# Shared expert's down-projection in rounded split products, two chunks behind the up-projections

## The edit

The product of the ups is written over SiLU's result `sil`, then rounded to `hidden_high`, and `sil` minus that goes rounded to `hidden_low`. The down weights are loaded raw and split into `shw2_high` and a rest that lies in two places (`shw2_low`, `shw2_low_end`). The down of a chunk is twelve rounded matmuls of 192 columns (four groups of rows times high x high, high x rest, rest x high). It runs two chunks behind the ups, across the tiles' borders. In the first two tiles GpSimd does the product and the subtraction, ScalarE the rounding between; in the others VectorE does all three. The rows are turned straight from `H2X`; the copies to `shx` are gone. The weight split adds three VectorE operations (one in the second feed-forward, two behind it), and for memory LATE is 5.

```diff
@@ -210,11 +210,11 @@
...
-        LATE = 4
+        LATE = 5
         VW = 2 * DH + 2
...
-        SHW = (NE - LATE) * EW
+        SHW = 12 * EW
         H2 = SHW + 8 * SI + SC * D
...
         CONSTS = MEM - 1400
@@ -316,32 +319,35 @@
...
         shs = work.rounded("shared_split", 8 * SI, s=4, g=2)
-        shw2 = work(SC * D, c=SC)
-        raw_shared = Region(H2, SHWORK)(4 * SI, s=2)
+        shw2_high = work.rounded("shared_down_high", SC * D, c=SC)
+        work = Region(H2, SHWORK)
+        raw_shared = work(4 * SI, s=2)
+        raw_down = work(SC * D, c=SC)
         H2X = Region(H2, SHWORK)(NB * ROW, b=NB)
...
         sx = work.rounded("rows_split", 2 * 3 * TT, b=2, s=3)
-        shx = work(BPT * D, j=BPT)
         sil = work(2 * TT, b=2)
-        gg = work(2 * TT, b=2)
+        hidden_high = work.rounded("shared_inner_high", 2 * TT, b=2)
         zo = work(BPT * D, j=BPT)
-        behind_rows = work(4 * ET, t=ET)
-        gates, gates2, tokens = work(ET), work(ET), work(ET)
+        shw2_low = work.rounded("shared_down_low", W2_SPLIT * D, c=W2_SPLIT)
+        eg = Region(work.at - W2_SPLIT * D, work.at)(2 * MI, b=2)
+        gates, tokens = work(ET), work(ET)
         need_f, need = work(ET), work(ET).bitcast(I32)
...
         up3 = work(TT)
-
+        late_rows = Region(work.at - TT, CONSTS)
+        behind_rows = late_rows(4 * ET, t=ET)
+        gates2 = late_rows(ET)
         ex_high = Region(work.at - TT, CONSTS).rounded("ex_x_high", 2 * 2 * P, b=2, k=2)
...
         ew = [work.rounded("ex_weights0", 2 * 3 * MI, s=2)]
-        esil, eg = work(2 * MI, b=2), work(2 * MI, b=2)
-        work = Region(SHWORK, SHWORK + 6 * TT + BPT * D + 4 * TT)
+        ex_low = work.rounded("ex_x_low", 2 * 2 * P, b=2, k=2)
+        esil = work(2 * MI, b=2)
+        work = Region(SHWORK, SHWORK + 6 * TT + 4 * TT)
         ew.append(work.rounded("ex_weights1", 2 * 3 * MI, s=2))
         assert work.at == SHWORK + 6 * TT
-        ex_low = work.rounded("ex_x_low", 2 * 2 * P, b=2, k=2)
-        work.at = SHWORK + 6 * TT + BPT * D
         egT = work(2 * MI, b=2)
...
         egate = work(2)
@@ -625,7 +632,7 @@
...
                         .then_inc(shared_in, 16)
-            sp.dma_start(shw2, d["shared"][:, 3 * SI:]).then_inc(shared_in, 16)
+            sp.dma_start(raw_down, d["shared"][:, 3 * SI:]).then_inc(shared_in, 16)
             def rows_in(row, b):
@@ -1059,11 +1066,12 @@
...
             def sh_turn(t, b):
-                pe.wait_ge(s_x.sem, s_x.done(t))
+                pe.wait_ge(g_norm.sem, g_norm.done(t))
                 pe.wait_ge(s_xt.sem, s_xt.done(t - 1))
                 for j in range(BPT):
-                    pe.transpose(PS[:, 0, P * j:P * j + P], shx[:, j, 0:DM], ident)
-                    tr = pe.transpose(PS[0:DT, 1, P * j:P * j + P], shx[:, j, DM:D], ident)
+                    row = H2X[:, BPT * t + j, :]
+                    pe.transpose(PS[:, 0, P * j:P * j + P], row[:, 0:DM], ident)
+                    tr = pe.transpose(PS[0:DT, 1, P * j:P * j + P], row[:, DM:D], ident)
                 tr.then_inc(s_tr.sem, 1)
             pe.wait_ge(pm_high, 2)
@@ -1111,7 +1119,7 @@
...
                     pe.wait_ge(s_xt.sem, s_xt.done(t))
-                pe.wait_ge(s_gg.sem, s_gg.recycled(n))
+                pe.wait_ge(s_pr.sem, s_pr.recycled(n))
                 for g in range(2):
                     for i, (w, x) in enumerate(((0, 0), (0, 1), (1, 0), (2, 2), (3, 2))):
@@ -1119,16 +1127,21 @@
...
-            def sh_down(t, m):
-                n = SC * t + m
+            def sh_down(n):
+                t, m = divmod(n, SC)
+                high = shw2_high[:, m, :]
+                low = shw2_low[:, m, :] if m < W2_SPLIT else shw2_low_end[:, m - W2_SPLIT, :]
                 pe.wait_ge(s_gg.sem, s_gg.done(n))
-                if m == 0:
+                if m == 0 and t == SECOND:
+                    pe.wait_ge(first_down, 1)
+                elif m == 0:
                     pe.wait_ge(s_z.sem, s_z.done(t - 1))
                 for j in range(BPT):
-
-                    mm = pe.matmul(PS[:, 6 + j // 2, D * (j % 2):D * (j % 2) + D], gg[:, m % 2, P * j:P * j + P],
-                                   shw2[:, m, :], start=m == 0 and j % 2 == 0, stop=m == SC - 1,
-                                   skip_group_check=True)
+                    a = slice(P * j, P * j + P)
+                    for i, (inner, w) in enumerate(((hidden_high, high), (hidden_high, low), (hidden_low, high))):
+                        mm = pe.matmul(PS[:, 6 + j // 2, D * (j % 2):D * (j % 2) + D], inner[:, n % 2, a], w,
+                                       start=m == 0 and j % 2 == 0 and i == 0, stop=m == SC - 1 and i == 2,
+                                       skip_group_check=True)
                 mm.then_inc(s_dn.sem, 1)
             def ex_turn(j):
@@ -1138,18 +1151,24 @@
...
+            DOWN = 2
+
             def sh_tile(t, b, more):
-                sh_up(t, b, 0)
-                for m in range(1, SC):
+                for m in range(SC):
+                    n = SC * t + m
                     if t is FIRST and m == 1:
...
                     sh_up(t, b, m)
+                    if t is FIRST and m == 1:
+                        grp_turn_rows(last)
                     if t is FIRST and m == 2:
...
                         grp_logits(last)
-                    sh_down(t, m - 1)
-                    if t is FIRST and m == 1:
-                        grp_turn_rows(last)
+                    if t == last and m == SC - 1:
+                        pe.wait_ge(s_xt.sem, s_xt.done(last))
+                        ex_turn(EX_FIRST)
+                    if n >= DOWN:
+                        sh_down(n - DOWN)
                     if t is SECOND and m == 3:
...
                     if t is FIRST and m == SC // 2 + 1:
@@ -1158,15 +1177,13 @@
...
                         sh_turn(t + 1, 1 - b)
-                if t == last:
-                    pe.wait_ge(s_xt.sem, s_xt.done(last))
-                    ex_turn(EX_FIRST)
-                sh_down(t, SC - 1)
             pe.wait_ge(shared_in, 96)
-            pe.wait_ge(sh_split, 8)
+            pe.wait_ge(sh_split, 11)
             for t in range(NT):
                 sh_tile(t, t % 2, t < last)
+            for n in range(SC * NT - DOWN, SC * NT):
+                sh_down(n)
             def ex_main(j, b, g):
@@ -1235,7 +1252,7 @@
...
             for s in (em_xt, ffs[0]["gelu"], ffs[1]["gelu"], w_exp, w_et, w_o, g_qk, g_exp, g_lexp, g_gtc, g_wtc, g_norm, g_ht,
-                      s_x, s_xt, s_silu, e_xt, e_silu, e_htc, e_w):
+                      s_xt, s_silu, e_xt, e_silu, e_htc, e_w):
                 s.start(act)
...
             for dst, name in ((wff1, "ff1_w"), (wff2, "ff2_w"), (wqkv, "qkv_w"), (wproj, "proj_w"),
@@ -1434,10 +1451,6 @@
...
-            def sh_rows(t):
-                act.wait_ge(s_tr.sem, s_tr.done(t - 1))
-                act.copy(shx, H2X[:, bass.ds(t * BPT, BPT), 0:D]).then_inc(s_x.sem, 1)
-
             def sh_turned(t, b):
...
                 act.copy(sx[:, b, 0, :], PS[:, 0, :]).then_inc(s_xt.sem, 1)
@@ -1465,8 +1478,6 @@
...
                     grp_exp_logits(t + 1)
-                if t == last - 1:
-                    sh_rows(0)
@@ -1491,7 +1502,7 @@
...
                         act.wait_ge(s_up.sem, s_up.done(n))
-                        act.wait_ge(s_gg.sem, s_gg.done(n - 1))
+                        act.wait_ge(s_pr.sem, s_pr.done(n - 1))
                         act.copy(up3, PS[:, 3 + 2 * (m % 2), :])
...
                     act.activation(sil[:, m % 2, :], PS[:, 2 + 2 * (m % 2), :], ACT.Silu).then_inc(s_silu.sem, 1)
@@ -1502,14 +1513,16 @@
...
                         act.activation(R[1], R[0], ACT.Exp).then_inc(r_exp, 1)
-                    if m == SC // 2 - 1 and more:
-                        sh_rows(t + 1)
+                    if t is SECOND and m == 1:
+                        act.wait_ge(s_dn.sem, s_dn.done(SC - 1))
+                        act.copy(zo[:, 0:2, :], two(6))
+                        act.copy(zo[:, 2:4, :], two(7)).then_inc(first_down, 1)
                     if more and m == sh_turn_at(t):
                         sh_turned(t + 1, 1 - b)
-                if t is FIRST:
-                    act.wait_ge(s_dn.sem, s_dn.done(SC - 1))
-                    act.copy(zo[:, 0:2, :], two(6))
-                    act.copy(zo[:, 2:4, :], two(7)).then_inc(first_down, 1)
+                    if t <= SECOND:
+                        act.wait_ge(s_pr.sem, s_pr.done(n))
+                        act.wait_ge(s_dn.sem, s_dn.recycled(n))
+                        act.copy(hidden_high[:, m % 2, :], sil[:, m % 2, :]).then_inc(s_hi.sem, 1)
...
                 sh_tile_act(t, t % 2, t < last)
@@ -1567,7 +1580,7 @@
...
             for s in (em_raw, em_norm, ffs[0]["out"], ffs[1]["out"], ffs[0]["half"], ffs[1]["half"], ffs[0]["low"], ffs[1]["low"], *w_drain, w_mx, w_sub, w_rs, w_norm, g_vg,
```

(60 more changed lines are left out.)

## What the kernel has to compute

```python
z = jax.nn.silu(xf @ sw1.T) * (xf @ sw3.T) @ sw2.T      # xf (4096, 192), inner width 1024
return (y + z).reshape(Bb, Ss, D)                       # y: top 2 of 16 experts, inner width 512
h = _layernorm(h + ffn(h))
```

## Baseline

| | |
|---|---|
| median time of 3 runs | 1280.14 us |
| the profiled execution's own time, and its span | 1281.54 us, 1279.7 us |
| mean granted TensorE clock | 0.972 of full speed |
| TensorE matmul busy | 1192.9 us (93%) |
| VectorE, ScalarE, GpSimd busy | 752.5 us, 606.5 us, 551.7 us |
| shared stage, 642 to 882 us of the span: TensorE busy | 236.22 us of 240.00, clock 1.00 |
| transfers of an expert's weights | 16 of 1,152 KB, 9.4 us from issue to landing |

### Profiler output for the unedited kernel

The page is one execution under the profiler, slowest core; times in us unless marked ns, Lnnn a source line. Parts: engine busy times, 40 slices in busy tenths (PEclk is TensorE's granted clock), DMA queues, the critical chain, the costliest instruction groups (busy, mean ns, idle before and its releaser), DMA issues.

```text
span 1279.7 us, 23726 instructions
## 1 busy us (share of the span) xinstructions
PE 1192.9 (93%) x7582; PEld 971.1 (76%) x7582; DVE 752.5 (59%) x1658; ACT 606.5 (47%) x994; POOL 551.7 (43%) x413
## 2 busy tenths in 40 slices
PE   5989999899999999999889999999899999999980
PEld 5987888666666888888778888887677777777760
DVE  2692555666674665767635322233677777777755
ACT  0124555455555555544453222223566666666643
POOL 0443335587883336132034676000466555654530
PEclk9997999999999999999899999999999999999995
DMA  9491000000003000000000645413333333333326
GB/s 296 159 276 55 1 1 1 1 1 2 0 1 92 1 1 1 2 1 1 1 1 13 226 169 157 134 56 151 67 54 52 51 54 51 53 53 51 54 26 200
DMA packets 68787, 82.16 MB, mean 64 GB/s; under 512 B 17088, under 2 KB 62944, under 8 KB 65632
## 3 DMA queue, kind: packets, MB, share of 16 engines
q1 hardware_dynamic: 51600, 63.34, 16.1%
q0 software_dynamic: 14624, 14.36, 7.5%
q10 hardware_dynamic: 2480, 3.30, 1.0%
HBM read 52.46 MB, written 28.51 MB: 63 GB/s over the span
## 4 chain that ended last, share of the span: by engine, by line
PE 60%; DMA 7%; issue 6%; DVE 6%; POOL 2%; ACT 1%; DVEq 0%; POOLq 0%; ACTq 0%
PE PS L1118 10%; PE PS L1209 7%; DMA acc_rows<-mem 6%; PE PS L1129 6%; PE PS L749 4%; PE PS L1193 4%; PE PS L761 3%; PE PS L1183 2%; PE PS L1186 2%; PE PS L1182 2%; PE PS L1202 2%; PE PS L784 2%; PE PS L833 2%; PE PS L764 2%; PE PS L812 2%
## 5 line engine op out<-in xcount | busy, mean ns | idle before, releaser
L2334 POOL DMA_INDIRECT acc_rows<-mem x79 | 186.7, 2363 | 266.3 <-DMA acc_rows<-mem 153.2
L1118 PE MATMUL PS<-rows_split,shared_split 128*128 128x512 f32 x640 | 162.3, 402 | 0.0
L2011 DVE TENSOR_TENSOR ex_weights<-mem,ex_weights 128x1536 fp32r<-128x1536 f32 x79 | 139.0, 1759 | 30.9 <-ACT ex_weights L1479 30.9
L1658 DVE TENSOR_TENSOR ff_inner<-mem,ff_inner 128x512 fp32r<-128x512 f32 x96 | 79.1, 824 | 107.2 <-ACT ff_inner L1305 107.1
L1118 PEld LDWEIGHTS PS<-rows_split,shared_split 128*128 128x128 f32 x640 | 118.4, 188 | 21.6
L749 PE MATMUL PS<-x_split,ff_split 128*128 128x512 f32 x480 | 130.0, 401 | 1.2 <-issue 1.2
L1209 PE MATMUL PS<-mem 128*128 x632 | 123.8, 339 | 0.8 <-ACT mem L1521 0.8
L1479 ACT CAST ex_weights<-mem 128x1536 fp32r x79 | 116.7, 1477 | 14.7 <-issue 4.5
L1209 PEld LDWEIGHTS PS<-mem 128*128 128x128 f32 x632 | 100.5, 189 | 29.3 <-issue 29.3
L1300 ACT ACTIVATE mem<-PS,mem 128x512 f32<-128x512 f32 x96 | 66.2, 690 | 96.7 <-PE PS L749 93.7
L749 PEld LDWEIGHTS PS<-x_split,ff_split 128*128 128x128 f32 x480 | 90.9, 191 | 23.2 <-issue 1.8
(11 more groups left out here) (317 smaller groups left out, 2495.0 us busy)
## 6 DMA issues: line engine op xcount, KB each, us to landing
mem<-in_experts SPq DMA_DIRECT2D x16, 1152.0 KB, 9.4
mem<-in_patches SPq DMA_DIRECT2D x7, 1536.0 KB, 7.5
sorted_rows<-mem SPq DMA_DIRECT2D x1, 7742.0 KB, 32.0
mem<-sorted_rows SPq DMA_DIRECT2D x79, 96.0 KB, 1.9
mem<-acc_rows SPq DMA_DIRECT2D x8, 384.0 KB, 6.5
out_dram<-mem SPq DMA_DIRECT2D x8, 384.0 KB, 2.6
acc_rows<-mem SPq DMA_DIRECT2D x7, 384.0 KB, 3.5
mem<-sorted_rows SPq DMA_DIRECT2D x79, 32.0 KB, 2.3
```

The source lines that it names most:

```text
L1118: mm = pe.matmul(PS[:, 2 + 2 * (m % 2) + g, :], shs[:, w, g, P * m:P * m + P], sx[:, b, x, :], start=i == 0, stop=i == 4)
L1658: dve.tensor_tensor(inner[:, 1, :], s["hid"][:, n % 2, :], plain(inner[:, 0, :]), ALU.subtract)\
L2011: dve.tensor_tensor(ew[b][:, 1, :], mem[:, bass.ds(w, 3 * MI)], plain(ew[b][:, 0, :]), ALU.subtract)\
L2334: pool.indirect_dma_start(ACC, bass.IndirectOffsetOnAxis(ap=tokidx[:, b:b + 1], axis=0), ey[:, b, :], None, compute_op=ALU.add).then_inc(e ...
```

## Expected

The prediction took TensorE to set the shared expert's time. Its terms, +6, -5, +4, +1.5, +2 and 0 us, were summed to +8 us, giving 1288 us, range 1273 to 1306.

## On the chip

Change in run time: +0.95%.

The change made the kernel slower: 1293.61 us (median of 4 runs, 1290.49 to 1295.91) against 1280.6 us, ratio 1.0095 with a 95% interval of 1.0076 to 1.0113, some 12 us. The profiled execution took 1290.49 us, span 1288.7 us. TensorE's busy time rose from 1192.9 to 1199.9 us, VectorE's from 752.5 to 815.5 us, GpSimd's from 551.7 to 572.3 us.

The account below looks back on a forecast made before the run.

Parts of the forecast that it names:

- Term 1: Shared expert's down on TensorE: twelve rounded matmuls at 0.104 us, 1.25 us a chunk against 1.16, +6 us in 64 chunks.
- Term 2: Shared expert: running two chunks behind removes TensorE's 5.1 us of waiting for GpSimd's product, -5 us.
- Term 3: First two tiles: GpSimd and ScalarE take about 3.5 us a chunk, so ScalarE's other work is no longer hidden, +4 us.
- Term 4: Between feed-forward and group stage: VectorE subtracts the low down weights, +1.5 us.
- Term 5: Late weight loading: a fifth late expert of 1,152 KB delays the first expert rows, +2 us.
- The long tail: Shared down: rounded matmuls under 256 columns need f32's passes, 3.84 us a chunk, about 1445 us; chance one in five.
- The other tail: Shared down: rounded matmuls stream at 0.09 us, 1.08 us a chunk, -6 us; with the removed wait 1273 us.
- the copies of rows on ScalarE: Row copies taken from ScalarE: claimed to have been hidden before, so removing them changes 0 us.

## Afterwards

### Why the prediction was right in direction and range, and wrong in its parts

The forecast was 1288 us, 8 us slower, with a range of 1273 to 1306. The kernel took 1293.6 us, ratio 1.0095, and 1293.4 us beside another set of runs of the kernel before: 11 to 13 us slower. That the sum of the forecast came near is in part luck: it held 6 us for a cost of about 3, had 4 us and 1.5 us for costs that did not appear, and had nothing for the largest single one, 5.3 us of a stalled routing.

**The main cause is the rounded down-projection.** With it alone undone, and the lag of two chunks, the rows turned in place and the fifth late expert kept, the kernel took 1282.73 us, 1.0005 of the kernel before, and the shared stage fell from 254.0 to 245.9 us. It cost in two ways. First, twelve rounded matmuls of 192 columns take TensorE no less time than the eight f32 instructions did: a chunk took 3.62 us against 3.58. In the later tiles the first ups of two tiles are 30.12 us apart against 29.75 in the kernel with the f32 down; that is 0.37 us a tile, about 3 us in eight. Second, its extra subtraction on GpSimd held up VectorE's routing, and TensorE waited 3.48 us for it and then took 1.79 us longer over the counting steps at half clock: 5.3 us. The two together are 8.2 us, against 8.1 us measured.

**Term 1, the down costs +6 us on TensorE: right in sign, too large.** The forecast took 0.104 us a matmul and 1.25 us for twelve against 1.16, and ups unchanged at 2.42. The 0.104 us lay below both of its rows, at most 0.13 us for 256 columns and 0.12 us for f32 instructions of 16. The matmuls start every 0.11 us and take 1.32 us, which alone would be +10 us in 64 chunks, but the ups in front of them now stand at 2.30 us: in these traces the first up starts 0.03 us after the last f32 instruction, and 0.11 us after the last rounded matmul. The whole chunk, +0.04 us, is what can be trusted, so two errors partly cancelled. The streamed columns do not set the pace: with 128 of the 192 columns the twelve took 1.29 us, the whole chunk 3.66 us, and that kernel's time was 1290.99 us. The Trainium skill, TensorE: Matmul & The Clock Gate, section LDWEIGHTS (loading the stationary operand), gives a load as columns / 1.2 ns, by estimate 107 ns for 128 columns; the measured 0.11 us agrees. An estimate from that figure is 12 x 0.107 = 1.28 us, still no less than the f32 down. No run changed the size of the stationary operand. Where more columns stream, splitting in three can win: at 512 columns the ups' rounded matmuls start every 0.23 us, so three are an estimated 0.70 us, against 0.86 us for the two instructions of one f32 product in the counting steps.

**Term 2, running two chunks behind gives back 5 us: right, but 2.7 us.** TensorE's 5.1 us of waiting for the product are gone. Yet the kernel with the f32 down and the lag has a shared stage of 245.9 us against 248.6. Two things took from the gain, and the forecast has neither. In the first tile TensorE has no down to do yet and waits 2.1 us, which it did not before, for ScalarE to normalise the last group's rows. And each of the later tiles is 29.75 us against 29.52 before: the down of a new tile now comes soon after the sum of the tile before is taken out of the same banks, and its chunk runs some 0.2 us longer. That reading of the 0.2 us comes from the timelines alone.

**Term 3, ScalarE's extra work in the first two tiles becomes visible, +4 us: the step that failed.** The size was near, 4 us against 5.3, and the mechanism was wrong, so that is luck. TensorE never waited for the inner activations there; the chain over GpSimd and ScalarE (1.24, 0.62 and 1.38 us) fitted into 3.62 us. What the sum never asked was what VectorE, which does the routing in the same stretch, loses to a GpSimd that is busier. Routing operations with two tensor inputs rose from 0.69 and 0.93 us to 1.10 and 1.31 us while reductions, with one input, stayed at 0.69. With GpSimd's subtraction cut from 512 to 16 columns, and VectorE's program untouched, they were back at 0.72 and 0.89 us, the wait vanished, the profiled shared stage lost 4.1 us and the time was 1285.5 us. The Trainium skill, SBUF — State Buffer, section Who interferes with whom, says that a VectorE instruction with two SBUF inputs contends with a GpSimd instruction that reads SBUF, and that a reduction does not; the trace agrees on both, 1.31 us against 0.69 us. Putting the counting matmuls two chunks later removed the wait at that place, but TensorE then waited 2.1 us for the next thing VectorE makes behind the chain and ran at half clock for 3.4 us behind it, and the profiled stage was only 0.6 us shorter: the chain's length is what counts and not where TensorE meets its end.

**Term 4, the weight subtractions on VectorE, +1.5 us: they cost nothing.** From the first group matmul to the first up it is 124.1 us against 124.2, and the group stage began 0.5 us later. VectorE had slack there.

**Term 5, the fifth late expert, +2 us: right in sign, but about 3 us, and for another reason.** Alone on the kernel before it gave 1284.53 against 1281.63 us, ratio 1.0025 (1.0006 to 1.0045), with an expert stage 2.7 us longer. The expert stage grew by 3.6 us in the kernel after. The forecast said that the first expert rows would come late. In the traces the thing that comes late is the store of the last tile's sums, 16.0 us from issue to landing instead of 13.3 beside one more expert's weights: GpSimd may not add to those rows before it has landed, and VectorE and then TensorE wait for GpSimd. TensorE's wait grew from 4.57 to 7.21 us, and the stretch at half clock behind it from 3.3 to 5.3 us. That chain is read from the traces; no run took the store away from the late weights.

**The long tail**, as many passes for a rounded matmul under 256 columns as for an f32 one, 12 x 0.32 us a chunk and 1445 us, did not come: the starts are 0.11 us apart. The other tail, matmuls at 0.09 us, failed on the same number. Its sum does not come out either: 0.08 us less in 64 chunks is 5 us and not 6, and 1280 - 5 - 5 is 1270 us, or about 1278 us with the other terms of the forecast, and not 1273. That the copies of rows on ScalarE were hidden was right: without them nothing got shorter that the stages show.

### What to carry to other kernels

Cost a split product of few columns by the number of its matmuls, not by the columns it streams: at 192 columns three rounded products did not beat one f32 product. Before giving GpSimd one more operation, look at what VectorE does in the same stretch and how many of its operations read two tensors from SBUF, above all if a chain of them ends in something TensorE needs. And a wait on TensorE can cost more than its length: behind the waits of 3.5, 4.6 and 7.2 us the work ran at half clock for 3.3 to 5.3 us more. Behind a wait of 2.1 us for ScalarE it did so in one profiled execution, and in the other executions with the same wait it did not.

### What was not expected of the hardware

- The start of a matmul in the trace depends on the kind of the one before: the first up stands 0.03 us behind the last f32 instruction and 0.11 us behind the last rounded matmul, so the same ten ups read as 2.42 us beside an f32 down and 2.30 us beside a rounded one. Compare whole periods between like instructions.
- A rounded matmul with a 128x128 stationary operand started every 0.11 us at 192 and at 128 columns.
- A 384 KB store took 13.3 us beside four experts' weights and 16.0 us beside five, where the profile of the kernel before has 3.5 us for the other tiles' stores.
